# Graph layers on one core: the second layer's own nodes are scaled on ScalarE, and VectorE's sum and eviction stand one group behind

## The chip, the cores and the metric

One core of a Trainium2 chip runs the whole program. The metric is the device time of one execution in microseconds (us). Engines: TensorE (PE in the profile, its weight loads PEld), VectorE (DVE), ScalarE (ACT), GpSimd (POOL) and SyncE (SP, which issues DMAs).

## What is computed

A graph of 6250 nodes with 128 features and 106250 directed edges sorted by destination passes two layers: an attention layer, and a message layer with a gated update. Only the second one is touched. Cut to what matters:

```python
h = maximum(layernorm(x), 0)
em = relu(layer_norm(concat(h[src], h[dst]) @ msg_w + msg_b)) * edge_weight
messages = segment_sum(em, dst) / counts
gate = sigmoid(h @ gate_w + gate_b)
h_new = relu(layer_norm(concat(h, messages) @ upd_w + upd_b))
x = x + gate * h_new + (1 - gate) * h
```

The change concerns `(1 - gate) * h`, added to x before the messages are known, and the half of the update that needs only the node's own features, `h @ upd_w[0:128] + upd_b`.

## The kernel before, in words

The nodes lie on 125 partitions, in 50 tiles of 125 nodes. Four tiles are a group, so there are 13 groups (`NG`), the last with two tiles. `node_x` holds x, `node_h` the normalized nodes after relu, both 125x50x128 in SBUF; `feat_h` holds the nodes turned over for TensorE.

After the tables of the second layer (`tables`, L712 and L720 on TensorE, L1325 on VectorE) comes the stage of the own part, one pass over the 13 groups in which each engine has its loop:

- TensorE, `update_own(g)` (L927): four matmuls of a 125-node tile by a 128x129 weight (the last column is the gate's) into `rows_ps[g % 2]`. `rows_ps` is a pair of PSUM areas of two banks each. Before group g it waits for `s_zh` to reach g - 1. Between the groups it takes `raw_turn` (L753; g = 3, 5, 7, 9) and `raw_project` (L760; g = 5, 7, 9, 11): the same table work for the rows of the first pair of edges.
- ScalarE, `gate_of(g)` (L1230): the sigmoid of the last column, after `s_u`. Behind it `raw_norm` (L1066; g = 1, 3, 5, 7) and `raw_features` (L1074; g = 4, 6, 8, 10).
- VectorE, `own_part(g)`: after `s_gate` it makes `rest`, one less the gate (L1767); multiplies `node_h` by it in place (L1769); adds that to `node_x` (L1773); and, once `node_h` is free, moves the own half of the update from PSUM with its bias into `node_h` (L1775), which counts up `s_zh`. Behind it `raw_rows` (L1354; g = 6, 8, 10, 12).

The order of the work is written out by hand: each engine runs its queue in program order, and semaphores tie the queues together. In the same stretch GpSimd gathers source rows for the message part (L643, thirteen indirect DMAs a pair of edge chunk and node window, into a ring of four).

The message part then runs 64 such pairs (128 loads of `pair_info` in both layers together). VectorE opens it with `nodes_of` (L1558). For pair k TensorE builds the messages (`msg_message`: L893 adds the gathered rows, L898 the destination rows, which counts up `s.m`). GpSimd gathers pair k after the index rows `rec` of that pair have come, and each block of it after `s.m` of pair k - 4. SP loads `rec` of pair k + 3 (L417, in `feed`) after all of `s.m` of pair k - 1. After the last pair the output stage reads `node_h`, and `added` puts the gated update onto `node_x`.

Of the kernel before, what the change touches and what calls it, by code (L numbers as in the profile page):

```python
# [9 lines left out]
ALU = mybir.AluOpType  # L10
ACT = mybir.ActivationFunctionType
# [4 lines left out]
D = 128  # L16
# [3 lines left out]
PP = 125  # L20
NT = 50
GT = 4
GROUPS = [(t, min(t + GT, NT)) for t in range(0, NT, GT)]
NG = len(GROUPS)
# [34 lines left out]
def gnn_layers(nc, a, out):  # L59
    with ExitStack() as ctx:  # L60
        def sb(name, shape, dt=F32):
            return ctx.enter_context(nc.sbuf_tensor(name, shape, dt))

        def sem(name):
            return ctx.enter_context(nc.semaphore(name))
# [20 lines left out]
        node_h = sb("node_h", [PP, NT, D])  # L86
# [43 lines left out]
        gate = sb("gate", [PP, NT])  # L130
        rest = sb("rest", [PP, NT])
# [226 lines left out]
        s_gate = sem("s_gate")  # L358
# [9 lines left out]
        gb = dst_rows  # L368
        s_rest = sem("s_rest")
        s_held = sem("s_held")  # L370
        s_zh = sem("s_zh")
        s_fin = sem("s_fin")
        s_out = sem("s_out")
# [3 lines left out]
        def ge(eng, s, v):  # L377
            if type(v) is not int or v > 0:
                eng.wait_ge(s, v)
# [24 lines left out]
        def nth(k, b):  # L404
            return k * NB + b
# [72 lines left out]
        def _(sp):  # L478
# [19 lines left out]
            def two_chunks(k):  # L498

                settle(sp)  # L500
                _, found = nc.values_load_multi_w_load_instructions(
                    listed[:, bass.ds(k * 4, 5)], engines=[sp.engine], min_val=0, max_val=NCH,
                    skip_runtime_bounds_check_because="the list counts the chunks")
                return found[0], found[4]
# [239 lines left out]
        def raw_group(n, b):  # L744
            return n * NGX + NG + b
# [243 lines left out]
        def raw_part(n):  # L989
            return PART0[n] + len(PARTS[n])  # L990
# [11 lines left out]
        def _(act):  # L1002
# [55 lines left out]
            def raw_deviations(n):  # L1058
                act.wait_ge(s_var, raw_part(n) + 1)
                nc.scalar.activation(raw_b[:, :], raw_a[:, :], ACT.Sqrt, bias=eps_col[:, :]).then_inc(s_sqrt, 1)  # L1060

            def raw_norm(n, b):
                act.wait_ge(s_norm_scale, raw_part(n) + 1)
                for t in range(*BLK[b]):
                    rows_t = xg[:, 0, t * P:(t + 1) * P]
                    i = nc.scalar.activation(rows_t, rows_t, ACT.Identity, bias=raw_nmr[:, t:t + 1], scale=raw_rstd[:, t:t + 1])  # L1066
                i.then_inc(s_norm, 1)

            def raw_features(n, b):
                t0, t1 = BLK[b]  # L1070
                cols = slice(0, (t1 - t0) * P)
                act.wait_ge(s_tr, raw_group(n, b) + 1)
                act.wait_ge(s_src_out[b % 2], 32 * (n + 1) * SLOT_GROUPS[b % 2])
                nc.scalar.activation(raw_f[:, b % 2, cols], raw_bank[b][:, cols], ACT.Relu).then_inc(s_ht, 1)  # L1074
# [28 lines left out]
            def split_high(s, k, u):  # L1103

                v = u % 2
                act.wait_ge(s.win, k + 1)
                ge(act, s.m, nth(k - 2, NB))
                nc.scalar.activation(dws[0:W, v, 0, :], dwin[0:W, v, :], ACT.Copy).then_inc(s.hi, 1)

            def split_mid(s, k, u):  # L1110
                act.wait_ge(s.res, k + 1)
                nc.scalar.activation(dws[0:W, u % 2, 1, :], dres[0:W, :], ACT.Copy).then_inc(s.mid, 1)
# [114 lines left out]
            def gate_of(g):  # L1227
                t0, t1 = GROUPS[g]
                act.wait_ge(s_u, g + 1)
                nc.scalar.activation(gate[:, t0:t1], rows_ps[g % 2][0:PP, 0:t1 - t0, D], ACT.Sigmoid,  # L1230
                                     bias=gate_b[0:PP, :]).then_inc(s_gate, 1)

            raw_deviations(1)
            for g in range(NG):
                gate_of(g)
                if g in RAW_NORM:
                    raw_norm(1, RAW_NORM.index(g))
                if g in RAW_FEATURES:
                    raw_features(1, RAW_FEATURES.index(g))
            split_high(msg, 0, 0)  # L1240
            split_mid(msg, 0, 0)
            for h in range(2):
# [44 lines left out]
        def _(dve):  # L1287
# [61 lines left out]
            def raw_rows(n, b, bias):  # L1349

                t0, t1 = BLK[b]
                nt = t1 - t0
                dve.wait_ge(s_proj, raw_group(n, b) + 1)
                dve.tensor_tensor(xg[:, 0, t0 * P:t1 * P].rearrange("p (j f) -> p j f", f=D),  # L1354
                                  raw_bank[b][:, 0:nt * P].rearrange("p (j f) -> p j f", f=D),
                                  bias[:, 0:D].unsqueeze(1).to_broadcast([P, nt, D]), ALU.add).then_inc(s_row, 1)
# [185 lines left out]
            def starts_of(slots):  # L1542

                settle(dve)
                _, found = nc.values_load_multi_w_load_instructions(  # L1545
                    slots, engines=[dve.engine], min_val=0, max_val=NT,
                    skip_runtime_bounds_check_because="the list is built within these bounds")
                return found
# [158 lines left out]
            def batch_stats(g):  # L1707
                t0, t1 = GROUPS[g]
                dve.wait_ge(s_gelu, g + 1)
                for c in range(t0 // 2, t1 // 2):  # L1710
# [8 lines left out]
                                          op1=ALU.mult))  # L1719
# [40 lines left out]
            raw_scale(1, msg)  # L1760


            def own_part(g):
                t0, t1 = GROUPS[g]
                nt = t1 - t0
                dve.wait_ge(s_gate, g + 1)
                dve.tensor_scalar(rest[:, t0:t1], gate[:, t0:t1], -1.0, 1.0, ALU.mult, ALU.add).then_inc(s_rest, 1)  # L1767
                dve.wait_ge(s_rest, g + 1)
                dve.scalar_tensor_tensor(out=node_h[:, t0:t1, :], in0=node_h[:, t0:t1, :], scalar=0.0,  # L1769
                                         in1=rest[:, t0:t1].unsqueeze(2).to_broadcast([PP, nt, D]), op0=ALU.max,  # L1770
                                         op1=ALU.mult).then_inc(s_held, 1)
                dve.wait_ge(s_held, 2 * g + 1)
                dve.tensor_tensor(node_x[:, t0:t1, :], node_x[:, t0:t1, :], node_h[:, t0:t1, :], ALU.add).then_inc(s_held, 1)  # L1773
                dve.wait_ge(s_held, 2 * g + 2)
                dve.tensor_tensor(node_h[:, t0:t1, :], rows_ps[g % 2][0:PP, 0:nt, 0:D],  # L1775
                                  upd_b[0:PP, :].unsqueeze(1).to_broadcast([PP, nt, D]), ALU.add).then_inc(s_zh, 1)

            dve.wait_ge(s_x1_out, NG * 32)
            for g in range(NG):
                own_part(g)  # L1780
                if g in RAW_ROWS:
                    raw_rows(1, RAW_ROWS.index(g), msg_b)

# [166 lines left out]
```

## Time and profile before

| | |
|---|---|
| time, median of 3 runs | 2282.85 us (2281.45 to 2283.06) |
| the profiled execution's own time | 2283.18 us |
| its span, first to last instruction | 2281.3 us |
| VectorE busy | 1741.9 us (76%) |
| GpSimd busy | 1644.2 us (72%) |
| TensorE busy | 1621.9 us (71%) |
| ScalarE busy | 1251.6 us (55%) |

The busy times are sums over the whole span, which has stages with different limits. Times in the rows are microseconds from the start of the span. In a row of the timeline the first number is the start, the second the length of the piece (of several merged instructions, if x is over 1), and in square brackets stands the idle time of the engine ahead of it and what ended that. "PEclk" is the clock granted to TensorE, 1.00 being 2.4 GHz and 0.50 being 1.2 GHz.

### The profile page before, as it was taken

Reading aid. Unit: us, or ns where it says so; the run is one execution under the profiler, and the core shown is the slowest. Engines: PE = TensorE matmul, PEld = TensorE weight load, DVE = VectorE, ACT = ScalarE, POOL = GpSimd, SP = SyncE. Lnnn points to the kernel's source line nnn. Section 1 sums busy time; section 2 is a strip of 40 time slices with the busy share of each in tenths; the row PEclk is TensorE's granted clock in tenths of the full one; section 3 lists DMA queues with packets and bytes.
Section 4 is the critical chain, followed back from the end, with each engine's and each line's share of the span. In section 5 each row is a group of like instructions: output and inputs, shape, how many; then the busy total and the mean of one; then the engine's idle time right before and its main releaser. Section 6 shows DMA issues by size and latency. Waiting matters only on the chain.

```text
span 2281.3 us, 45356 instructions
## 1 busy us (share of the span) xinstructions
PE 1621.9 (71%) x10088; PEld 1174.6 (51%) x10088; DVE 1741.9 (76%) x6236; ACT 1251.6 (55%) x4120; POOL 1644.2 (72%) x1744
## 2 busy tenths in 40 slices
PE   6488887787777777777775667666766766766666
PEld 4256555555555555555564445455545554544444
DVE  6787777777777677767778888788888787777876
ACT  5344444443444444444554776676667666666665
POOL 5777777777777777777137777777777777777774
PEclk9799999999999999999877888788888889888998
DMA  8433333333333333332242333333332333333322
GB/s 187 98 86 86 84 80 84 84 78 78 84 85 77 84 78 86 77 85 70 53 113 66 82 77 83 83 82 77 83 83 76 83 83 76 83 76 83 77 68 62
DMA packets 176754, 189.22 MB, mean 83 GB/s; under 512 B 100940, under 2 KB 132708, under 8 KB 176564
## 3 DMA queue, kind: packets, MB, share of 16 engines
q0 software_dynamic: 54192, 111.40, 19.7%
q1 hardware_dynamic: 120965, 75.89, 13.2%
q10 hardware_dynamic: 1472, 0.73, 0.2%
q14 instruction: 104, 0.85, 0.1%
q8 instruction: 21, 0.34, 0.1%
HBM read 172.91 MB, written 14.97 MB: 82 GB/s over the span
## 4 chain that ended last, share of the span: by engine, by line
POOL 13%; DVE 10%; issue 9%; PE 9%; ACT 8%; DVEq 1%; DMA 1%; POOLq 0%; ACTq 0%
POOL room L643 13%; PE psum L893 4%; ACT room L1208 3%; DVE room L1828 3%; PE psum L898 3%; ACT room L1211 2%; ACT room L1188 1%; PE psum L720 1%; DVE room L1814 1%; ACT room L1200 1%; PE psum L911 1%; DMA room<-src_table,rec 1%; DVE room L1901 1%; DVE dfar L1571 0%; DVEq L1545 0%
## 5 line engine op out<-in xcount | busy, mean ns | idle before, releaser
L643 POOL DMA_INDIRECT room<-src_table,rec x1638 | 1568.3, 957 | 518.2 <-issue 486.3
L893 PE MATMUL psum<-room,ident 128*128 128x384 f32 (+1 forms) x512 | 289.9, 653 | 323.9 <-ACT room L1211 213.8
L1188 ACT ACTIVATE room<-psum 128x128 f32<-128x128 f32 x832 | 216.7, 271 | 302.5 <-DVE room L1814 302.5
L820 PE MATMUL psum<-room 128*125 128x128 f32 x1664 | 255.0, 293 | 88.0 <-ACT room L1138 83.9
L1120 ACT ACTIVATE room<-psum 128x384 f32<-128x384 f32 (+1 forms) x256 | 130.3, 509 | 291.5 <-PE psum L792 271.6
L911 PE MATMUL psum<-room 128*125 128x128 f32 x1664 | 271.1, 307 | 21.1 <-ACT room L1200 20.2
L1609 DVE TENSOR_TENSOR room<-psum,room 128x384 f32<-128x384 f32 (+1 forms) x256 | 150.9, 589 | 173.8 <-ACT room L1120 96.3
L820 PEld LDWEIGHTS psum<-room 128*125 128x125 f32 x1664 | 209.7, 194 | 139.5 <-ACT room L1138 139.0
L893 PEld LDWEIGHTS psum<-room,ident 128*128 128x128 f32 x512 | 94.6, 231 | 345.2 <-ACT room L1211 163.3
L898 PEld LDWEIGHTS psum<-room 125*128 125x128 bf16 x2496 | 198.3, 113 | 143.1 <-issue 121.5
L1828 DVE SCALAR_TENSOR_TENSOR room<-room,rstd_e,msg_beta 128x128 f32<-128x128 f32 x832 | 242.8, 349 | 10.2
L911 PEld LDWEIGHTS psum<-room 128*125 128x125 f32 x1664 | 233.0, 213 | 26.2 <-issue 17.6
L1814 DVE TENSOR_TENSOR room<-psum,msg_g 128x384 f32<-128x384 f32 (+1 forms) x256 | 150.1, 586 | 122.0 <-PE psum L898 119.2
L802 PE MATMUL psum<-room,natt 128*125 128x384 f32 (+1 forms) x512 | 233.7, 540 | 5.7 <-DVE room L1609 5.4
L792 PE MATMUL psum<-ident,room 128*128 128x128 f32 x832 | 144.6, 289 | 117.0 <-DMA room<-src_table,rec 115.9
L1804 DVE TENSOR_SCALAR room<-nfree,rec 128x125 f32<-128x125 f32 x832 | 223.4, 368 | 0.0
L898 PE MATMUL psum<-room 125*128 125x128 bf16 x2496 | 220.4, 246 | 0.0
L1129 ACT ACTIVATE room<-room,nloc 125x384 f32<-125x384 f32 (+1 forms) x256 | 163.8, 640 | 90.5 <-DVE nloc L1624 85.3
L792 PEld LDWEIGHTS psum<-ident,room 128*128 128x128 f32 x832 | 99.3, 144 | 185.1 <-DMA room<-src_table,rec 171.6
L785 PE MATMUL psum<-room 128*128 128x384 bf16 (+1 forms) x768 | 181.9, 347 | 17.5 <-DVE room L1601 17.5
L1188 ACT ACTIVATION_READ_ACCUMULATOR room<-psum 128x1 f32 x832 | 168.5, 203 | 0.0
L810 PEld LDWEIGHTS psum<-ident,room 125*128 125x128 f32 x832 | 110.9, 146 | 104.7 <-issue 73.7
(259 smaller groups left out, 2738.6 us busy)
## 6 DMA issues: line engine op xcount, KB each, us to landing
room<-dst_perm SPq DMA_DIRECT2D x128, 416.0 KB
room<-src_table,rec POOLq DMA_INDIRECT x1638
src_table<-rows SPq DMA_DIRECT2D x24, 224.0 KB
node_x<-in_x SPq DMA_DIRECT2D x5, 560.0 KB
x_rows<-node_x SPq DMA_DIRECT2D x12, 224.0 KB
out_rows<-node_x SPq DMA_DIRECT2D x12, 224.0 KB
rec<-rec_rows SPq DMA_DIRECT2D x125, 19.5 KB
pair_info<-pair_list SPq DMA_DIRECT2D x128, 2.0 KB
```

Source lines behind the costliest of these rows:

```text
L643: pool.indirect_dma_start(out=xg[:, u, t * P:(t + 1) * P], out_offset=None, in_=table[:, :], in_offset=bass.IndirectOffsetOnAxis(ap=rec[:, ...
L785: nc.tensor.matmul(m_bank[c][:, cols], dws[:, v, p, :], oht[:, v, t0 * P:t1 * P], start=(p == 0), stop=False, skip_group_check=True)
L792: i = nc.tensor.matmul(m_bank[c][:, j * P:(j + 1) * P], xg[:, u, t * P:(t + 1) * P], ident[:, :], start=False, stop=(t == t1 - 1), is_tran ...
L802: nc.tensor.matmul(logit_bank[c][0:W, cols], natt[:, :], act_m[:, c, cols], start=True, stop=True).then_inc(s.logit, 1)
L820: i = nc.tensor.matmul(sum_bank[u % 2][0:W, 0:D], prob[:, c, t - t0, 0:W], xg[:, u, t * P:(t + 1) * P], start=(t == 0), stop=(t == T - 1), ...
L893: nc.tensor.matmul(msg_bank[b][:, cols], ident[:, :], xg[:, u, t0 * P:t1 * P], start=True, stop=False, skip_group_check=True)
L898: i = nc.tensor.matmul(msg_bank[b][:, j * P:(j + 1) * P], oht[0:W, v, t * P:(t + 1) * P], dws[0:W, v, p, :], start=False, stop=(t == t1 - ...
L911: i = nc.tensor.matmul(sum_bank[u % 2][0:W, 0:D], pm[:, u % 2, t, 0:W], zr[:, b, j * P:(j + 1) * P], start=(t == 0), stop=(t == T - 1), sk ...
L1188: i = nc.scalar.activation(sq[:, j * P:(j + 1) * P], msg_bank[b][:, j * P:(j + 1) * P], ACT.Square, accum_out=var_e[:, c, j:j + 1])
L1804: i = dve.tensor_scalar(pm[:, v, t, 0:W], nfree[:, v, :], rec[:, u, T + t:T + t + 1], rec[:, u, 2 * T + t:2 * T + t + 1], ALU.is_equal, AL ...
L1814: dve.tensor_tensor(hgs[:, c, 0:nt * P].rearrange("p (j f) -> p j f", f=D), msg_bank[b][:, 0:nt * P].rearrange("p (j f) -> p j f", f=D), m ...
L1828: i = dve.scalar_tensor_tensor(out=xz[:, c, j * P:(j + 1) * P], in0=hgs[:, c, j * P:(j + 1) * P], scalar=rstd_e[:, c, j:j + 1], in1=msg_be ...
```

## The change

The product moves from VectorE to ScalarE, as `kept`: an activation with relu for each tile, with `rest` of that tile as its scale column. `kept(g - 1)` stands in ScalarE's queue behind `gate_of(g)`. VectorE's loop makes `rest` of group g first and then, of group g - 1, the sum into `node_x` and the eviction into `node_h`.

```diff
+            def kept(g):
+                act.wait_ge(s_rest, g + 1)
+                for t in range(*GROUPS[g]):
+                    i = nc.scalar.activation(node_h[:, t, :], node_h[:, t, :], ACT.Relu, scale=rest[:, t:t + 1])
+                i.then_inc(s_kept, 1)
+
             raw_deviations(1)
             for g in range(NG):
                 gate_of(g)
+                if g > 0:
+                    kept(g - 1)
                 if g in RAW_NORM:
                     raw_norm(1, RAW_NORM.index(g))
                 if g in RAW_FEATURES:
                     raw_features(1, RAW_FEATURES.index(g))
+            kept(NG - 1)
...
-            def own_part(g):
-                t0, t1 = GROUPS[g]
-                nt = t1 - t0
+            def rest_of(g):
+                t0, t1 = GROUPS[g]
                 dve.wait_ge(s_gate, g + 1)
                 dve.tensor_scalar(rest[:, t0:t1], gate[:, t0:t1], -1.0, 1.0, ALU.mult, ALU.add).then_inc(s_rest, 1)
-                dve.wait_ge(s_rest, g + 1)
-                dve.scalar_tensor_tensor(out=node_h[:, t0:t1, :], in0=node_h[:, t0:t1, :], scalar=0.0,
-                                         in1=rest[:, t0:t1].unsqueeze(2).to_broadcast([PP, nt, D]), op0=ALU.max,
-                                         op1=ALU.mult).then_inc(s_held, 1)
-                dve.wait_ge(s_held, 2 * g + 1)
+
+            def own_part(g):
+                t0, t1 = GROUPS[g]
+                nt = t1 - t0
+                dve.wait_ge(s_kept, g + 1)
                 dve.tensor_tensor(node_x[:, t0:t1, :], node_x[:, t0:t1, :], node_h[:, t0:t1, :], ALU.add).then_inc(s_held, 1)
-                dve.wait_ge(s_held, 2 * g + 2)
+                dve.wait_ge(s_held, g + 1)
                 dve.tensor_tensor(node_h[:, t0:t1, :], rows_ps[g % 2][0:PP, 0:nt, 0:D],
                                   upd_b[0:PP, :].unsqueeze(1).to_broadcast([PP, nt, D]), ALU.add).then_inc(s_zh, 1)
 
             dve.wait_ge(s_x1_out, NG * 32)
-            for g in range(NG):
-                own_part(g)
+            for g in range(NG + 1):
+                if g < NG:
+                    rest_of(g)
+                if g > 0:
+                    own_part(g - 1)
                 if g in RAW_ROWS:
                     raw_rows(1, RAW_ROWS.index(g), msg_b)
```

## Rows read from the trace of the kernel before

**Rows 1.** Busy time by stretch: PE, PEld, DVE, ACT, POOL, PEclk, DMA share, GB/s.

```profile
1189.00:1221.00 32.00, 17.81 (x123) 15.95 (x123) 29.96 (x58) 9.98 (x31) 25.00 (x23) 0.87 0.18 46
```

**Rows 2.** Chain of waits, the stretch 1189 to 1221 us, shares by line.

```profile
by line: DVE node_h L1769 25.5%; DVE node_x L1773 25.5%; DVE node_h L1775 24.0%; DVE room L1354 6.5%; PE psum L927 6.5%; DVE rest L1767 5.0%; issue 4.4%; ACT L1230 4.0%; ACT gate L1230 1.7%; DVE side L1559 0.4%; DVE side L1558 0.4%; DVEq L1
```

**Rows 3.** Groups by line and shape: busy us, mean ns | idle, VectorE, 1189 to 1221 us.

```profile
L1769 DVE SCALAR_TENSOR_TENSOR node_h<-node_h,rest 125x512 f32<-125x512 f32 x12 | 8.3, 692 | 0.4
```

**Rows 4.** Timeline, one turn of a PSUM bank, groups 2 to 4.

```profile
1196.19 0.69 DVE L1775 TENSOR_TENSOR node_h<-psum,upd_b 125x512 f32<-125x512 f32 x1
...
1196.80 0.16 DVE L1767 TENSOR_SCALAR rest<-gate 125x4 f32<-125x4 f32 x1
1196.99 0.69 DVE L1769 SCALAR_TENSOR_TENSOR node_h<-node_h,rest 125x512 f32<-125x512 f32 x1
...
1197.03 1.12 PE L927 MATMUL psum<-upd_w,feat_room 128*125 128x129 f32 x8 [0.44 <-DVE node_h L1775]
1197.72 0.69 DVE L1773 TENSOR_TENSOR node_x<-node_x,node_h 125x512 f32<-125x512 f32 x1
...
1198.18 0.26 ACT L1230 ACTIVATE gate<-psum,gate_b 125x4 f32<-125x4 f32 x1 [0.58 <-PE psum L927]
1198.34 0.59 ACT L1074 ACTIVATE rows<-psum 128x512 f32<-128x512 f32 x1
```

**Rows 5.** The line L1255: least, median and greatest ns, first and last start.

```profile
L1255 ACT ACTIVATE dst_rows<-upd_beta,gate x10: 385/386/386, 2234.9 to 2237.5; 125x128 f32<-125x128 f32 x10
```

**Rows 6.** Timeline, the stage's beginning.

```profile
1189.38 1.64 ACT L1066 ACTIVATE room<-room,raw_nmr,raw_rstd 128x128 f32<-128x128 f32 x4
1189.44 0.22 DVE L1767 TENSOR_SCALAR rest<-gate 125x4 f32<-125x4 f32 x1 [1.20 <-ACT gate L1230]
...
1191.98 2.06 PE L927 MATMUL psum<-upd_w,feat_room 128*125 128x129 f32 x8 [6.12 <-DVE node_h L1775]
...
1194.07 0.26 ACT L1230 ACTIVATE gate<-psum,gate_b 125x4 f32<-125x4 f32 x1 [3.06 <-PE psum L927]
...
1194.37 0.34 DVE L1767 TENSOR_SCALAR rest<-gate 125x4 f32<-125x4 f32 x1 [0.27 <-ACT gate L1230]
```

**Rows 7.** Busy time by stretch, 1190 to 1195 us (columns of Rows 1).

```profile
1190.00:1195.00 5.00, 2.81 (x11) 2.57 (x12) 4.52 (x9) 1.28 (x4) 3.79 (x4) 0.50 0.18 48
```

**Rows 8.** Timeline, TensorE, the first matmuls of two message pairs.

```profile
2071.01 1.10 PE L893 MATMUL psum<-room,ident 128*128 128x512 f32 x2 [2.56 <-DMA room<-src_table,rec]
...
2168.97 2.08 PE L893 MATMUL psum<-room,ident 128*128 128x512 f32 x2 [2.74 <-DMA room<-src_table,rec]
```

**Rows 9.** Timeline, the stage's end and the message part's first instruction.

```profile
1216.20 0.68 PE L927 MATMUL psum<-upd_w,feat_room 128*125 128x129 f32 x4 [0.48 <-DVE node_h L1775]
...
1219.42 0.43 DVE L1773 TENSOR_TENSOR node_x<-node_x,node_h 125x256 f32<-125x256 f32 x1
...
1219.88 0.42 DVE L1775 TENSOR_TENSOR node_h<-psum,upd_b 125x256 f32<-125x256 f32 x1
1220.22 0.55 DVE L1354 TENSOR_TENSOR room<-psum,msg_b 128x384 f32<-128x384 f32 x1
1220.68 0.20 DVE L1558 TENSOR_SCALAR side<-iota_p,pair_info 128x1 f32<-128x1 f32 x1
```

**Rows 10.** Waits of TensorE, 1875 to 2230 us: us in total, times, longest.

```profile
PE psum L893 <- DMA room<-src_table,rec: 105.7, 59, 4.4
```

**Rows 11.** Timeline, TensorE, where pairs 1, 42 and 63 begin.

```profile
1245.80 2.08 PE L893 MATMUL psum<-room,ident 128*128 128x512 f32 x2 [3.75 <-ACT room L1211]
...
1874.99 1.98 PE L893 MATMUL psum<-room,ident 128*128 128x512 f32 x2 [3.60 <-ACT room L1211]
...
2217.93 1.10 PE L893 MATMUL psum<-room,ident 128*128 128x512 f32 x2 [2.73 <-DMA room<-src_table,rec]
```

**Rows 12.** Timeline, the load of pair 5's rec, and GpSimd's first gather after it.

```profile
1255.76 0.38 SPq L417 DMA_DIRECT2D rec<-rec_rows  x1
...
1258.90 0.94 POOL L643 DMA_INDIRECT room<-src_table,rec  x1 [2.69 <-DMA rec<-rec_rows]
```

More of the change, by code:

```diff
@@ L370, in gnn_layers @@
         s_held = sem("s_held")
+        s_kept = sem("s_kept")
         s_zh = sem("s_zh")
@@ L1760, in _ @@
             raw_scale(1, msg)
+            def rest_of(g):
+                t0, t1 = GROUPS[g]
+                dve.wait_ge(s_gate, g + 1)
+                dve.tensor_scalar(rest[:, t0:t1], gate[:, t0:t1], -1.0, 1.0, ALU.mult, ALU.add).then_inc(s_rest, 1)
             def own_part(g):
@@ L1765, in own_part @@
                 nt = t1 - t0
-                dve.wait_ge(s_gate, g + 1)
-                dve.tensor_scalar(rest[:, t0:t1], gate[:, t0:t1], -1.0, 1.0, ALU.mult, ALU.add).then_inc(s_rest, 1)
-                dve.wait_ge(s_rest, g + 1)
-                dve.scalar_tensor_tensor(out=node_h[:, t0:t1, :], in0=node_h[:, t0:t1, :], scalar=0.0,
-                                         in1=rest[:, t0:t1].unsqueeze(2).to_broadcast([PP, nt, D]), op0=ALU.max,
-                                         op1=ALU.mult).then_inc(s_held, 1)
-                dve.wait_ge(s_held, 2 * g + 1)
+                dve.wait_ge(s_kept, g + 1)
                 dve.tensor_tensor(node_x[:, t0:t1, :], node_x[:, t0:t1, :], node_h[:, t0:t1, :], ALU.add).then_inc(s_held, 1)
-                dve.wait_ge(s_held, 2 * g + 2)
+                dve.wait_ge(s_held, g + 1)
                 dve.tensor_tensor(node_h[:, t0:t1, :], rows_ps[g % 2][0:PP, 0:nt, 0:D],
```

## The prediction

> **What bounds the kernel now.** I read first the stage that the change touches [rows 1]; it runs from 1189 to 1221 us, and behind it come the 64 message pairs and the output stage. VectorE is busy for 29.96 of the 32 us of the stage, ScalarE for 9.98: VectorE is full, ScalarE has room. The chain of waits says the same [rows 2]: the three wide VectorE instructions of `own_part` (L1769, L1773, L1775) hold 75% of it. Each takes 0.69 us at full width [rows 3, 4], twelve times. So the stage looks like one that gains from taking work off VectorE. Whether it does hangs on what a group waits for, and for that I read one round trip of a PSUM bank in the order of time.
>
> The bank pair `rows_ps` has two members. TensorE writes group g into bank g % 2 (`update_own`, L927) and waits for `s_zh` to reach g - 1, that is, for L1775 of group g - 2 to have emptied that bank. In [rows 4] L1775 of group 2 starts at 1196.19 and ends at 1196.88; TensorE starts group 4 at 1197.03; the gate of group 4 starts at 1198.18. Meanwhile VectorE is working on group 3, whose gate was ready earlier. That overlap, one group at TensorE and ScalarE and another at VectorE, is what the second bank buys.
>
> **The change, part by part.**
>
> *Values.* The gate is a sigmoid, so one less the gate is not negative, and relu(node times rest) equals max(node, 0) times rest. The new code does what it says; no rival comes from there.
>
> *Taken from VectorE.* L1769: 8.3 us in twelve instructions [rows 3] and one at half the width; with its pitch of 0.73 us (1196.99 to 1197.72 in [rows 4]) some 9.1 us of VectorE's queue. This counts only if VectorE stays the bound.
>
> *Added to ScalarE.* Four activations of 125x128 with a scale taken from a column (two in the last group), so 50 in all. No row shows Relu with a scale column alone. The nearest is L1255, Copy with a scale column at the same shape: 386 ns each, and nine steps from the first start to the last, (2237.5 - 2234.9) / 9 = 0.29 us [rows 5]. Four take 3 x 0.29 + 0.39 = 1.27 us. The upper end is L1066, with a scale and a bias column: 1.64 us for four [rows 6]; the lower end is 4 x 0.26, the gate's own duration [rows 4], 1.05 us. I take 1.27, since L1255 has the same operands. No table load is added: L1074 is a Relu and runs straight behind the sigmoid in [rows 4].
>
> *The order.* This is the step that decides. ScalarE's queue becomes gate(g), products of g - 1, gate(g + 1), and so on. VectorE's sum of g - 1 waits for these products, and L1775 of g - 1 stands behind that sum. TensorE's group g + 1 waits for L1775 of g - 1. So: bank of g - 2 emptied, TensorE g, gate(g), products g - 1, sum g - 1, L1775 of g - 1, TensorE g + 1. Every arrow is a wait or a queue order, and nothing in the circle can overlap: emptying a bank now comes one group later, which uses up the second bank. One turn per group, from [rows 4] at the full clock:
> - L1775's end to TensorE's start: 1197.03 - 1196.88 = 0.15
> - TensorE's start to the gate's start: 1198.18 - 1197.03 = 1.15
> - gate to the next activation: 1198.34 - 1198.18 = 0.16
> - four products: 1.27
> - ScalarE's end to VectorE's start: 0.04 (gate to L1767 at 1194.33 and 1194.37 [rows 6])
> - sum, start to the next start: 0.72, as between the wide instructions now; L1775: 0.69
>
> That is 4.18 us, where now a group costs VectorE 29.96 / 13 = 2.3 us with the raw rows [rows 1]. VectorE's `rest` of group g stands beside the products. The raw rows, `raw_turn`, `raw_project`, `raw_norm` and `raw_features`, 0.5 to 1.64 us at a time [rows 4, 6], each lie in the 3 us in which their engine would wait: they cost nothing. Without that cover the four `raw_norm` would add up to 1.64 us each and the four `raw_features` up to 0.59 us, 9 us at most. No DMA and no instruction of SP or GpSimd is moved.
>
> *The clock.* TensorE's first group after a wait of 6.12 us runs at the lower of the two levels, 0.50 granted (1.2 GHz), and takes 2.06 us instead of 1.12 [rows 6, 7], so 2.09 - 1.15 = 0.94 us more on the turn. In the changed stage TensorE would idle 3.0 us in most turns. The message pairs show both outcomes of such waits: after 3.75 and 3.60 us the same first matmuls took 2.08 and 1.98 us [rows 11], after 2.56 us 1.10, after 2.74 us 2.08 [rows 8] and, in another pair, after 2.73 us 1.10 [rows 11]. How many of the ten turns are slow is unknown: at least one (group 2, whose wait stays as long), at most ten. I take five: the first groups follow a long wait, and from group 5 on the raw matmuls fill TensorE's gaps.
>
> *The sum.* Products of group 0 start at 1189.44 + 0.22 + 0.04 = 1189.70 (behind L1767 [rows 6]) and end at 1190.97; the sum starts at 1191.01, L1775 runs from 1191.73 to 1192.42, and TensorE's group 2 starts at 1192.57 (now 1191.98). Ten turns lead to group 12: 10 x 4.18 + 5 x 0.94 = 46.5, so 1239.07. The tail: two-tile TensorE group 0.68 [rows 9] and 0.03 to the gate, then 0.16 + 1.27 + 0.04 + 0.72; L1775 of group 11 to the next start 0.61 (1196.19 to 1196.80 [rows 4]); raw rows 0.46, the last sum and L1775 0.46 + 0.34 (starts in [rows 9]): 4.77 us. L1558, which opens the message part, starts at 1243.84 instead of 1220.68: **23.2 us later**. With one slow turn it is 19.4, with ten 27.9; with products at L1066's price twelve of them add 12 x 0.37 = 4.4, at the lower end they take off 12 x 0.22 = 2.6.
>
> *What comes behind.* GpSimd is the other runner. In the last third of the pairs TensorE waits for gathered rows, 105.7 us in 59 waits [rows 10]. Pairs begin 15.35 us apart up to there ((1874.99 - 1245.80) / 41) and 16.33 after it ((2217.93 - 1874.99) / 21) [rows 11]; without the gathers' pace pair 63 would begin some 20.6 us earlier. So a later start could vanish in that slack, if GpSimd kept its own time. It doesn't: at pair 5 it waited 2.69 us for `rec` (an ordinary pause is 0.30), and SP issues that load only when TensorE has finished the messages of pair 1 [rows 12]. GpSimd already hangs on the message part's beginning by 2.4 us, so what makes that later makes every gather from pair 5 on later by the same. The 23.2 us pass whole to the end.
>
> The profiled execution took 2283.18 us, with a span of 2281.3, 0.33 us above the median of the runs, 2282.85. 2283.18 + 23.2 = 2306.4, and against the median **2306.0 us**, 1.0% slower.
>
> **One rule against the trace.** L1769 does in 0.69 us on VectorE what I price at 1.27 on ScalarE. The Trainium skill, ScalarE: Activation LUTs, section Rules for kernel authors, advises VectorE rather than ScalarE for relu and mul; the rows of this case agree in direction. As a statement about the cost of the instruction alone it gives rival 3 below.
>
> **The rivals.** About 0.2%, 4.6 us, is what a measurement of this kernel can tell from no change.
> 1. *The gathers' slack eats it.* The stage gets 23 us longer, but GpSimd runs on, and the end moves by 23.2 - 20.6 = 2.6 us: 2285.5. For it: [rows 10, 11]. Against it: the wait for `rec` [rows 12]. It would need that load to come from before the pairs. Chance 0.03.
> 2. *The other side: the stage gets shorter.* If TensorE, ScalarE and VectorE still worked on different groups, VectorE would lose 0.72 us a group, 9 us in all. The place is the wait of `update_own`; it decides from the point at which emptying a bank does not stand behind the products of the same group (a third bank, or L1775 ahead of the sum). Even then only GpSimd's 2.4 us would reach the end, since at pair 5 it would be back at its own pace: 2280.4, within 0.2%. Against it: the code has two banks and this order. Chance 0.03, a third of it for more than 0.2%.
> 3. *Only the dearer instruction counts*: the turn stays half overlapped, and the path gets 1.27 - 0.69 = 0.58 us longer for 12.5 groups, 7.3 us: 2290.1. Against it: no queue order gives this overlap. Chance 0.04.
>
> **How the numbers follow.** The forecast has 0.90. Its own bounds run from 23.2 - 3.8 - 2.6 = 16.8 us (2299.7) to 27.9 + 4.4 = 32.3 us (2315.2); both extremes together are unlikely, so the range is 2300 to 2313, which leaves out the rivals, 0.10, and the corners, less than 0.10. Slower by over 0.2%: forecast and rival 3, 0.94. Same: rival 1 and most of rival 2, 0.05. Faster: 0.01.
>
> **What would show it.** In the changed profile L927 should idle some 3 us ahead of each group, released by the eviction that is L1775 now; VectorE should idle about 2.5 us a group, released by the products; the products should take 0.39 us with a pitch of 0.29; groups should follow one another at 4.2 to 5.1 us; the message part should open near 1244 us; GpSimd should stand still at pair 4 or 5 for some 20 us; and the pairs' pace should stay as it is. The prediction is wrong if the groups follow at under 3.5 us, or if the message part opens 20 us later and the end does not.

## The result, and the profile after

The changed kernel takes **2309.5 us** (median of six runs, 2307.9 to 2310.7) against 2282.5 us before in the same measurement (2280.3 to 2283.4): 27.0 us more, a ratio of 1.012 with an interval of 1.0107 to 1.0133. The forecast was 2306.0 us, with a range of 2300 to 2313.

Two executions stand outside the six: the profiled one, with 2304.55 us five less than that median, and one with 2312.79. In the profile the lines shift by one in ScalarE's part (the gate is L1231, the new products are L1237) and by more in VectorE's (`rest` is L1776, the sum L1782, the eviction, which moves the own half from PSUM, L1784). The chain of waits in the stage, 1186 to 1246 us, answers to [rows 2]:

```profile
by line: PE psum L928 34.9%; ACT node_h L1237 24.3%; DVE node_x L1782 14.6%; DVE node_h L1784 14.1%; issue 5.5%; ACT gate L1231 3.7%; ACT L1231 2.1%; DVE room L1364 0.8%; DVE rest L1776 0.4%; DVE turned L1571 0.4%; DVE side L1568 0.3%; DVE 
```

Before, the three wide VectorE lines held 75% and TensorE 6.5%. Now the path goes round: TensorE 35%, the products 24%, the sum 15%, the eviction 14%. No engine is full any more, which the busy times by stretch show (columns as in [rows 1]; first the whole stage, then two parts of it):

```profile
1186.00:1246.00 60.00, 29.11 (x123) 26.17 (x123) 22.11 (x46) 25.00 (x81) 36.33 (x38) 0.53 0.17 43
1200.00:1210.00 10.00, 6.45 (x27) 5.92 (x27) 2.90 (x7) 4.49 (x14) 7.56 (x9) 0.50 0.21 53
1210.00:1215.00 5.00, 1.54 (x10) 1.41 (x11) 2.38 (x5) 1.80 (x6) 3.78 (x5) 0.84 0.17 42
```

VectorE is busy for 22.1 of 60 us, where it was 29.96 of 32; TensorE's granted clock is 0.53 on average and 0.50 through most of the stage. One turn, in the timeline, answers to [rows 4]:

```profile
1219.69 2.05 PE L928 MATMUL psum<-upd_w,feat_room 128*125 128x129 f32 x8 [1.14 <-DVE node_h L1784]
1221.78 0.26 ACT L1231 ACTIVATE gate<-psum,gate_b 125x4 f32<-125x4 f32 x1 [2.53 <-PE psum L928]
1221.94 1.26 ACT L1237 ACTIVATE node_h<-node_h,rest 125x128 f32<-125x128 f32 x4
1222.08 0.17 DVE L1776 TENSOR_SCALAR rest<-gate 125x4 f32<-125x4 f32 x1 [2.53 <-ACT gate L1231]
...
1223.24 0.69 DVE L1782 TENSOR_TENSOR node_x<-node_x,node_h 125x512 f32<-125x512 f32 x1 [0.99 <-ACT node_h L1237]
1223.97 0.69 DVE L1784 TENSOR_TENSOR node_h<-psum,upd_b 125x512 f32<-125x512 f32 x1
...
1224.80 2.05 PE L928 MATMUL psum<-upd_w,feat_room 128*125 128x129 f32 x8 [3.06 <-DVE node_h L1784]
```

Read it downwards: but for `rest`, which runs beside the products, each line starts within 0.15 us of the end of the one above it, across three engines, and the last line is the first one again, 5.11 us later. The brackets name the chain: the sum waits for the products, TensorE for the eviction. The waits of the whole stage, in microseconds in total, times and longest, are these:

```profile
ACT gate L1231 <- PE psum L928: 32.2, 11, 3.7
...
PE psum L928 <- DVE node_h L1784: 29.0, 11, 6.7
DVE rest L1776 <- ACT gate L1231: 25.7, 12, 2.5
DVE node_x L1782 <- ACT node_h L1237: 12.1, 12, 1.3
```

Every engine waits for the next one in the circle. From the first gate to L1568, the opening of the message part, it is 1245.42 - 1186.45 = 58.97 us; before, 1220.68 - 1189.07 = 31.61. The stage is 27.36 us longer. GpSimd shows where that goes on (its gathers of pairs 4 and 5, as in [rows 12]):

```profile
1263.54 0.94 POOL L644 DMA_INDIRECT room<-src_table,rec  x1 [29.94 <-DMA rec<-rec_rows]
...
1283.77 0.94 POOL L644 DMA_INDIRECT room<-src_table,rec  x1 [4.10 <-DMA rec<-rec_rows]
```

It stands still for 34 us until `rec` comes, and does not stand still again. Between the two profiled executions alone the difference is 21.4 us, since in the changed one the stage began 2.6 us sooner and GpSimd needed 964.0 us from pair 5 to its last gather (1283.77 to 2247.79) instead of 967.7 (1258.90 to 2226.60). The earlier beginning lies ahead of everything that was changed, and in the traces of experiments 1 to 4, whose loads and gathers are those of the kernel before, the second figure is 965.2 to 965.6. So both look like differences between executions; one profile of each kernel can't show it. The medians, 27.0 us apart, differ by the stage's own growth.

### The profile page after: what moved, and what is told of

The parts are those of the page before. It is cut to its first block, busy times and chain, and to the rows that moved or that the text cites. A ratio compares the mean times of both kernels' runs of the same rounds, so it can differ in the third digit from the quotient of the medians.

```text
span 2302.7 us, 45393 instructions
## 1 busy us (share of the span) xinstructions
PE 1627.3 (71%) x10088; PEld 1181.7 (51%) x10088; DVE 1730.7 (75%) x6223; ACT 1266.1 (55%) x4170; POOL 1636.6 (71%) x1744
## 4 chain that ended last, share of the span: by engine, by line
POOL 17%; issue 10%; PE 8%; DVE 8%; ACT 7%; DVEq 1%; DMA 1%; POOLq 0%; ACTq 0%
POOL room L644 17%; PE psum L894 3%; ACT room L1209 2%; DVE room L1840 2%; PE psum L899 2%; ACT room L1212 1%; ACT room L1189 1%; PE psum L721 1%; PE psum L928 1%; DVE room L1826 1%; ACT node_h L1237 1%; DMA room<-src_table,rec 1%; ACT room L1201 1%; DVE room L1913 0%; DVE stats L1324 0%
## 5 line engine op out<-in xcount | busy, mean ns | idle before, releaser
L912 PEld LDWEIGHTS psum<-room 128*125 128x125 f32 x1664 | 230.9, 211 | 27.5 <-issue 19.8
```

The lines of the kernel that those rows point to most:

```text
L912: i = nc.tensor.matmul(sum_bank[u % 2][0:W, 0:D], pm[:, u % 2, t, 0:W], zr[:, b, j * P:(j + 1) * P], start=(t == 0), stop=(t == T - 1), sk ...
```

## The experiments

Every time stands beside runs of the kernel before on the same chip, and the ratio is to these.

**1. The order alone.** The product goes back to VectorE, the lag of one group stays:

```diff
-                if g > 0:
-                    kept(g - 1)
...
             def own_part(g):
...
+                dve.wait_ge(s_rest, g + 1)
+                dve.scalar_tensor_tensor(out=node_h[:, t0:t1, :], in0=node_h[:, t0:t1, :], scalar=0.0,
+                                         in1=rest[:, t0:t1].unsqueeze(2).to_broadcast([PP, nt, D]), op0=ALU.max,
+                                         op1=ALU.mult).then_inc(s_kept, 1)
                 dve.wait_ge(s_kept, g + 1)
```

> The product stays on VectorE (the multiply and relu of four tiles in one instruction, as before), but the product, the sum and the eviction stand one group behind, as in the changed kernel. Theory (the order closes a circle over both PSUM banks): one turn is 0.15 + 1.15 + 0.26 + 0.04 + 0.20 + 0.73 + 0.72 + 0.69 = 3.94 us at the full clock and 4.88 at the lower one, close to the changed kernel's 4.18 and 5.12, so about 2306 to 2307 us. Rival (the dearer products on ScalarE make the loss): VectorE's work is that of the kernel before, so about 2282.5 us.

Measured: 2302.2 us, ratio 1.0093 (1.0076 to 1.0109). The same instructions on the same engines as before, in another order, cost 20 of the 27 us. TensorE's groups in its timeline:

```profile
1201.79 1.12 PE L928 MATMUL psum<-upd_w,feat_room 128*125 128x129 f32 x8 [1.84 <-DVE node_h L1779]
1205.61 2.06 PE L928 MATMUL psum<-upd_w,feat_room 128*125 128x129 f32 x8 [2.70 <-DVE node_h L1779]
1210.36 1.33 PE L928 MATMUL psum<-upd_w,feat_room 128*125 128x129 f32 x8 [0.34 <-DVE node_h L1779]
```

A turn takes 3.82 us after a group at the full clock and 4.75 after one at the lower; seven of the ten are slow. The expectation was 4 us too high, since each turn was 0.12 us shorter (the product started 0.08 us after `rest`, not 0.20) and fewer turns began at the lower clock than in the changed kernel, where nine of ten did. The rival, 2282.5, is out.

**2. The lag taken away, the products left on ScalarE.**

```diff
                 gate_of(g)
-                if g > 0:
-                    kept(g - 1)
+                kept(g)
...
-            for g in range(NG + 1):
-                if g < NG:
-                    rest_of(g)
-                if g > 0:
-                    own_part(g - 1)
+            for g in range(NG):
+                rest_of(g)
+                own_part(g)
```

> The products stay on ScalarE, but the lag is gone: products of group g stand right behind gate g, and VectorE does rest, sum and eviction of the same group. Theory (circle): a bank is emptied before the other one is needed, and VectorE's own chain sets the pace: 0.22 + 0.04 + 1.27 + 0.04 + 0.72 + 0.61 = 2.90 us a group, a stage of about 39 us instead of 59 (before: 31.6), so about 2290 us. Rival (products on ScalarE make the loss): 50 activations are still there, so it stays near 2309.5 us.

Measured: 2288.0 us, ratio 1.003 (1.0019 to 1.004). From the first gate to the message part 38.75 us, 7.1 more than in the kernel before, with eight of ten groups 2.8 to 3.4 us apart. All 50 activations are there, and some 20 us are gone. What is left, 6 to 7 us, is the price of the products where they stand in VectorE's own chain: it waits for them in each of the 13 groups, 16.9 us in all, and is rid of the 8.3 us and more that they took on VectorE.

**3. The circle cut in another place.** The lag and the products stay, but the bank is emptied into a spare buffer (a third of `rows`, free in this stage) without standing behind the sum of its group:

```diff
-                dve.wait_ge(s_held, g + 1)
-                dve.tensor_tensor(node_h[:, t0:t1, :], rows_ps[g % 2][0:PP, 0:nt, 0:D],
+                dve.wait_ge(s_held, 2 * g + 1)
+                dve.wait_ge(s_zh, g + 1)
+                dve.tensor_copy(node_h[:, t0:t1, :], rows[0:PP, 2, 0:nt, :]).then_inc(s_held, 1)
...
+            def evict(g):
...
+                ge(dve, s_held, 2 * g)
+                dve.tensor_tensor(rows[0:PP, 2, 0:nt, :], own_half(g)[0:PP, 0:nt, 0:D],
...
+            def own_half(g):
+                return rows_ps[g % 2]
...
                 if g > 0:
                     own_part(g - 1)
+                if g < NG:
+                    evict(g)
```

> The changed kernel, but each group's half is evicted into a spare buffer in SBUF without standing behind the sum of its own group; a copy into the nodes' buffer is added behind the sum (13 more VectorE instructions). Theory (circle): the turn of 4.2 to 5.1 us then spans two groups, and ScalarE's or VectorE's own work of 2.3 to 2.6 us a group sets the pace: a stage of 31 to 36 us, so 2282 to 2288 us. Rival (the products' price or ScalarE's queue): it stays near 2309.5 us or gets slower by the copies, up to 9 us.

Measured: 2283.1 us, ratio 1.0002 (0.9992 to 1.0011). Thirteen more VectorE instructions, and all of the 27 us are back. The stage by engine:

```profile
1189.00:1222.00 33.00, 21.31 (x123) 19.04 (x123) 26.44 (x57) 24.86 (x81) 25.28 (x26) 0.76 0.21 52
```

ScalarE is busy for 24.9 us of 33 and VectorE for 26.4: the work is now shared between the two, and the stage is nearly as long as before, 32.6 us from the first gate to the message part against 31.6. The 13 copies take back part of VectorE's relief, so this run does not show what a shorter stage would be worth.

**4. The clock.** Matmuls whose result nobody reads fill TensorE's waits:

```diff
+            def filler(g):
+                to = banks[7] if g < 9 else banks[0]
+                if g >= 9:
+                    pe.wait_ge(s_row, raw_group(1, 0) + 1)
+                for n in range(3 if g in RAW_PROJECT else 6):
+                    nc.tensor.matmul(to[0:PP, 0:D], feat_h[:, GROUPS[g][0] + n % 2, :], upd_w[:, 0:D], start=True, stop=True)
...
                 update_own(g)
+                if 1 < g < NG - 1:
+                    filler(g)
```

> The changed kernel with matmuls added behind each group of TensorE from group 2 on, into a bank that is free at that time; nobody reads their result. They fill TensorE's waits and end before the next bank is free. Theory (nine of ten turns are 0.94 us longer because TensorE's matmuls run at the lower clock after its wait): the turns shrink from 5.12 to 4.18 us, the stage by 8 to 9 us, so about 2301 us. Rival (the clock is not what makes the turn 5.1 us, or the fillers get in the way): 2309.5 us or slower.

Measured: 2301.2 us, ratio 1.0085 (1.0068 to 1.0102). More work on TensorE, and 8 us less:

```profile
1191.98 2.05 PE L928 MATMUL psum<-upd_w,feat_room 128*125 128x129 f32 x8 [6.70 <-DVE node_h L1793]
1197.09 1.12 PE L928 MATMUL psum<-upd_w,feat_room 128*125 128x129 f32 x8 [1.14 <-DVE node_h L1793]
1201.27 1.12 PE L928 MATMUL psum<-upd_w,feat_room 128*125 128x129 f32 x8 [1.31 <-DVE node_h L1793]
1205.44 1.12 PE L928 MATMUL psum<-upd_w,feat_room 128*125 128x129 f32 x8 [1.75 <-DVE node_h L1793]
```

Only the first turn is slow, 5.11 us; the others are 4.18 us. From the first gate to the message part it is 1239.44 - 1188.49 = 50.95 us, 8.0 less than in the changed kernel. The busy times of that stretch have TensorE at 219 matmuls (123 in the changed kernel) and a granted clock of 0.90:

```profile
1189.00:1240.00 51.00, 28.19 (x219) 26.36 (x219) 21.80 (x46) 24.16 (x78) 38.40 (x37) 0.90 0.19 50
```

**5 and 6. What carries the delay to the end.** SP loads pair k + 3's `rec` when pair k - 1's gathers have landed, and no longer when TensorE has finished that pair's messages, in the changed kernel (5) and in the kernel before (6). That the load also waits for VectorE's products with the weights of pair k - 1 (`s.pm`) stays as it was:

```diff
-                        ge(sp, s.m, nth(k - 1, NB))
+                        if n == 0:
+                            ge(sp, s.m, nth(k - 1, NB))
+                        elif type(k) is not int or k > 0:
+                            for b, (t0, t1) in enumerate(BLK):
+                                sp.wait_ge(s.xg[(u - 1) % U][b], turns(s, k - 1, (u - 1) % U, U, 16 * (t1 - t0), last))
```

> The changed kernel, but in the message part SP loads the index rows of pair k + 3 when the gathers of pair k - 1 have landed and their products with the weights are made, no longer when TensorE has finished the messages of pair k - 1. Theory (GpSimd hangs on this load at pairs 4 and 5, so the whole delay of the stage reaches the end): pair 4 can start as soon as the first block of pair 0 is done, pair 5 at GpSimd's own pace, about 8 to 9 us earlier, so about 2301 us. Rival (TensorE's late beginning reaches the end by TensorE itself, or the ring of four buffers holds GpSimd as long): 2309.5 us.

Measured: 2300.9 us, ratio 1.0091 (1.0076 to 1.0106). GpSimd's gathers of pairs 4, 5 and 6:

```profile
1260.15 0.95 POOL L648 DMA_INDIRECT room<-src_table,rec  x1 [26.45 <-DMA rec<-rec_rows]
1278.02 0.95 POOL L648 DMA_INDIRECT room<-src_table,rec  x1 [1.78 <-PE psum L903]
1294.67 0.95 POOL L648 DMA_INDIRECT room<-src_table,rec  x1 [0.65 <-issue]
```

Pair 5 starts 31.3 us after the message part's opening (at 1246.75) instead of 38.3, and the end follows: 7 us at pair 5, 8 at the end. So TensorE's part in the load's wait carried 7 to 8 of the 27 us. The rest has two carriers here: pair 4 still waits for its `rec`, whose load goes out at 1257.33, 10.6 us after the opening and behind VectorE's products of pair 0, and pair 5 waits for the ring of buffers (L903, TensorE's messages of pair 1).

> The kernel before, with the same earlier load of the index rows. Theory: only the 2.4 us that GpSimd waited at pair 5 come back, so about 2280 us, within 0.2% of no change. Rival (GpSimd's waiting is no part of the path): 2282.5 us; a gain of 5 us or more would speak against the theory too.

Measured: 2279.9 us, ratio 0.9992 (0.9983 to 1.0001). The size agrees with 2.4 us, but the interval does not exclude no change at all. In the profile GpSimd's wait at pair 5 is gone.

**7 and 12. Both cures together**, the spare buffer of 3 and the load of 5 on the changed kernel, measured on two chips:

> The spare buffer and the earlier load together, on the changed kernel. Theory: with a stage of 31 to 36 us GpSimd runs at its own pace from the first gather, so the end is that of the kernel before less the 2.4 us: about 2280 us; VectorE's relief in the stage is worth nothing more, because GpSimd sets the end. Rival (VectorE's or TensorE's start sets the end): it follows the stage's length, 2282 to 2288 us.

> The kernel with the spare buffer, the earlier load and the products on ScalarE again, beside the two. If the product's place on ScalarE is worth something to GpSimd, this one is 2 to 4 us ahead of a shifted one without the pause; if it is worth nothing, they agree within 1.5 us, at about 0.25% under the kernel before.

Measured: 2275.8 us, ratio 0.9977 (0.9968 to 0.9986), and 2275.5 us, ratio 0.9972 (0.9962 to 0.9983). This is the version that beats both kernels, by some 6 us, more than the 2.4 expected. The rest stands in the first 39 gathers after the tables (pairs 1 to 3): from the first start to the last they take 49.2 and 48.4 us here, 51.7 in the kernel before (1186.97 to 1238.64) and in 6, so 2.5 to 3.3 us that were not in the sum. In 6, 7 and 12 GpSimd does not wait at all from its first gather to its last, and that whole way is 2.8 and 3.8 us shorter in 7 and 12 than in 6.

**8 to 11. Is that the product's new place?** As 7, but with the product on VectorE as in 1 (8), the same with ten or 26 one-column fills at VectorE's beginning (10, 11), and 2 once more (9):

> As the kernel with the spare buffer and the earlier load (2275.8 us), but the product of a group is again one multiply with relu on VectorE. Theory (that kernel gained 3.5 us more than the 2.4 expected because VectorE's product and sum, back to back, hold up GpSimd's gathers, and with the product on ScalarE they no longer do): at least 8 of the first 39 gathers take over 1.1 us again, against 3, and the end comes back to about 2279 to 2281 us. Rival (the spare buffer, or the stage's length, gave the gain): about 2276 us, with 3 slow gathers.

> A second look at the kernel with the products on ScalarE in the same group, for the count of slow gathers: at most 3 of the first 39 over 1.1 us, and the message part opening 38 to 40 us after the first gate. Rival (slow gathers come and go by run): 8 or more.

> As the kernel with the spare buffer, the earlier load and the product on VectorE, with ten one-column fills added at VectorE's beginning, which shift its later instructions and take under 1 us where VectorE waits for the input. The kernel without them showed a pause of 3 to 4 us on VectorE in every fourth pair, with no wait that the profile names, and no wait of TensorE for gathers. Theory (that pause comes with the place of VectorE's instructions and hid what the product's place is worth): with another place the pause is gone, TensorE waits for gathers again in the last pairs, and the time is that of the kernel before less 2 to 6 us. Rival (the pause belongs to this order of work): it stays, and the time is that of the kernel before or 1 us over it.

> The same with 26 fills: another shift. Theory: as with ten, unless this place too is one with the pause; of the two at least one is without it. Rival: the pause stays in both.

Measured: 8 takes 2286.7 us, ratio 1.0005 (0.9995 to 1.0014); 10 takes 2283.9, 1.0014 (1.0005 to 1.0023); 11 takes 2287.2, 1.003 (1.0019 to 1.0041); 9, a single run, 2292.1 us beside a median of 2285.1 before, with 38.6 us from the first gate to the message part and three of 39 gathers over 1.1 us, both as expected. Both parts of the theory of 8, 10 and 11 failed. Of the first 39 gathers one takes over 1.1 us in 10 and 11, and in 8 one, with a second at 1.10, where the theory wanted eight or more, so a product on VectorE is not enough to slow them. And another place for VectorE's instructions did not remove its pause. It stands in VectorE's waits of the message part in all three (here 10, from 1240 us to the end of the pairs):

```profile
DVE room L1841 <- issue: 41.6, 13, 3.8
```

Thirteen times (twelve in 11), once in four pairs, VectorE waits some 3 us for nothing that the profile names, and every fourth pair takes about 16.8 us instead of 15.5. The loop of the message part is written out over four pairs, so that is once a turn. In the traces of 7 and 12 this line is absent. With it TensorE never waits for gathers, and the stage is longer too, 35.3 to 36.4 us from the first gate to the message part, against 32.4 and 31.0 in 7 and 12. So these three kernels end by another rule than 7 and tell nothing about what the product's place is worth at the end. What the pause is stays open.

## Why the prediction came out, step by step

- **The order** was the step that decides, and it held: experiments 1 and 3 change it in opposite directions, with cost and cure in the size foreseen.
- **The turn** was put at 4.18 us at the full clock and 5.12 at the lower. The trace has 4.18 and 5.11; experiment 4 has 4.18 in nine turns out of ten. One sign was off: VectorE waits twice in a turn, 2.53 us ahead of `rest` for the gate and 0.99 for the products, where 2.5 were expected, all for the products.
- **The products** were priced at 1.27 us for four, 0.386 us each, by the Copy with the same operands [rows 5]. They take 1.26, with a median of 389 ns. The Trainium skill (ScalarE: Activation LUTs, section What ACT_TABLE_LOAD costs) gives 186 ns and 0.833 ns an element, and about 93 ns for each operand that is a column. The estimate from these figures is 386 ns for 128 elements and one column, and the trace, with 389, agrees.
- **The clock** is the term that was mis-sized. Five slow turns were assumed; nine of ten were slow, and the last, two-tile group took 1.19 us instead of 0.68. That is 4 x 0.94 + 0.5 = 4.3 us, and 23.2 + 4.3 = 27.5 is the 27.36 measured. The reason given, that from group 5 on the raw matmuls would keep the clock up, was wrong but for group 6: there the matmuls of group 5 and its raw rows had run until 1209.7, 0.7 us ahead. Behind groups 7 and 9 the wait was 1.14 us, and the next group was slow all the same; behind groups 6, 8 and 10 there are no raw matmuls, and the wait was 3.06 us.
- **The delay passes whole**: GpSimd waited for `rec` as foreseen, for longer than the 20 us named: 34, made up, nearly, of the stage's 27.4, the 2.4 that it had waited before, and 3.4 by which its first 39 gathers were faster (48.3 us instead of 51.7). The prediction named one tie, TensorE's messages ahead of the load; experiment 5 shows that this one carries 7 to 8 of the 27 us, and leaves the rest with that load's other wait, for VectorE's products, and with the ring of buffers. Rival 1, in which the gathers' slack eats the delay, would have given 2285.5 us.
- **Rival 2** (the groups overlap and the end hardly moves) is what experiment 3 makes on purpose, though with 13 copies and no shorter stage: 2283.1 us. Its price, at most the 2.4 us that GpSimd waited, was too low: 7 and 12 gain 5.7 and 6.4, some 3 of it in the first 39 gathers.
- **Rival 3** (only the dearer instruction, 7.3 us) is close to what experiment 2 measures, 6 to 7 us, with the lag gone. As the price of this change it was 20 us short.

## What to carry to other kernels

Before an engine's step is moved one iteration later, walk round the buffer that the step frees: count the waits and queue positions from the moment the buffer is empty to the moment it is empty again, and see whether as many iterations fit into that circle as there are buffers. A full engine in the table of busy times says only that it is worth relieving as long as the others overlap with it; with the circle closed, TensorE was busy for 29 of the stage's 60 us, VectorE for 22 and ScalarE for 25.
A stage's loss or gain reaches the end only by the runner that is last there: find which load or buffer ties that runner to the stage, and price that tie first.

## What the runs showed of the hardware

- Extra matmuls shortened the kernel through TensorE's clock. In nine of ten turns of the changed stage TensorE's group took 2.05 us, at 0.50 granted, after waits of 1.14 to 3.06 us (6.71 ahead of the first); with fillers that make the waits 1.14 to 1.75 us and raise the number of matmuls from 123 to 219, the stage ran at 0.90. Work that is thrown away took 8 us off the kernel. The length of the last wait alone does not decide: after the same 1.14 us the group was slow in the changed kernel, twice, and fast with fillers, and in experiment 1 it was slow after 0.77 us and fast after 1.84.
- GpSimd's gathers depend on what VectorE does at that time, and on the moment. Of the first 39, 12 took over 1.1 us instead of 0.94 in the kernel before and in experiment 6 alike, one in the changed kernel, and eight in experiment 4, where VectorE is busy for only 21.8 of 51 us. One of them, in the kernel before:

```profile
1197.72 0.69 DVE L1773 TENSOR_TENSOR node_x<-node_x,node_h 125x512 f32<-125x512 f32 x1
1197.80 1.43 POOL L643 DMA_INDIRECT room<-src_table,rec  x1 [0.30 <-issue]
...
1198.44 0.69 DVE L1775 TENSOR_TENSOR node_h<-psum,upd_b 125x512 f32<-125x512 f32 x1
```

  The gather ends 0.1 us after L1775. So it is with all 21 of these in the kernel before, the changed one and experiment 4: a wide sum or eviction starts 0.44 to 0.65 us into the gather, straight behind another wide VectorE instruction, and the gather ends 0.09 us after that one's end. In experiments 8, 10 and 11 the same instructions run back to back but mostly start at other points of a gather, which fits how few of theirs take longer; some that start there do not slow it (three evictions in experiment 12), so what more it takes stays open. The Trainium skill (GPSIMD Engine Reference, section 1. Specifications) names the cause that I took for it: SBUF interfaces shared with VectorE, with contention where VectorE's instruction has two SBUF inputs. The trace agrees that a VectorE instruction holds the gather, but in 14 of the 21 it is the eviction, one of whose two inputs comes from PSUM.
